# Routing stage: a tile group's router laid into the next groups' attention, layer norms moved from VectorE to ScalarE, and the first norms ahead of the key and value work

### What does this kernel compute?

```python
# x: (2, 2048, 512), context: (2, 77, 512); 16 heads of 32
x = x + xattn(context, layernorm(x), Wq, bq, Wk, bk, Wv, bv, gamma, beta)   # stage A: cross attention, then its own norm
h = layernorm(x)                      # stage B, "routing": read as (S=2, B=2048, 512)
ln1 = layernorm(h, ln1_weight, ln1_bias)
q, k, v = split(ln1 @ qkv_weight.T)   # 16 query heads, 4 key/value heads
attn_out = causal_attention(q, k, v)  # over S = 2 positions: row 0 sees one key, row 1 sees two
hidden = h + attn_out @ proj_weight.T
ln2 = layernorm(hidden, ln2_weight, ln2_bias)
probs = softmax(ln2 @ router_weight.T)        # 16 experts
top_p, top_i = top_k(probs, 2)
# position of each entry in its expert = running count over all tokens; 640 entries per expert are kept
h2 = gelu(buf[ln2 rows] @ moe_w1.T) @ moe_w2.T     # stage C, "experts"
x = x + hidden + scatter(h2 * top_p)
x = x + crossing(layernorm(x), context)            # stage D, unchanged
x = x + tree_ffn(x)                                # stage E, unchanged
```

### Which lines change?

In stage A the VectorE norms the first tiles before it takes the keys and values out of PSUM, and spreads the key and value work behind the first three groups. In stage B the second layer norm becomes one ScalarE activation a tile, without weight and bias; these are applied after the transpose, per column block, four activations a tile, and again for the gathered rows of stage C. The logits are copied from PSUM by ScalarE; `choice` and `slots` are done a turn later, the indirect writes two turns later still in the GpSimd program. With two keys the queries and the router of the turn before are interleaved on TensorE, and VectorE reads the second keys and values straight from PSUM.

```diff
@@ -671,6 +673,8 @@
                         pe.wait_ge(S["a_zfree"], 2 * HALF + 2)
                     with pe.Fori(0, QUADS) as g:
                         queries(b, g)
+                    if b == 0:
+                        pe.wait_ge(S["kv_ready"], 1)
                     scores(b, 0, 0)
...
@@ -720,9 +727,9 @@
                     pe.wait_ge(S["b_lhi"], fourth(n, u))
                     pe.wait_ge(S["b_llo"], fourth(n, u))
                     if u == 0 and n:
-                        pe.wait_ge(S["b_kv"], fourth(n - 1, 3))
-                        if n >= 2:
-                            pe.wait_ge(S["b_scat"], n - 1)
+                        taken_out(n - 1, 3)
+                        if n >= 3:
...
@@ -794,20 +804,31 @@
                 for n in range(TURNS):
                     if n == WTURNS:
                         pe.wait_ge(S["w_split"], 3)
-                    for two in ((0, 1), (2, 3)):
-                        for u in two:
-                            keys_values(n, u)
-                        if second_key(n):
-                            for u in two:
-                                queries(n, u)
-                    if n:
-                        for u in range(WIDE):
-                            second_normed_out(n - 1, u)
+                    keys_values(n, 0)
+                    keys_values(n, 1)
+                    if second_key(n):
+                        queries(n, 0)
+                        second_normed_out(n - 1, 0)
+                        second_normed_out(n - 1, 1)
+                        queries(n, 1)
+                        second_normed_out(n - 1, 2)
+                        second_normed_out(n - 1, 3)
+                        keys_values(n, 2)
+                        keys_values(n, 3)
                         router(n - 1)
+                        queries(n, 2)
+                        queries(n, 3)
+                    else:
+                        keys_values(n, 2)
+                        keys_values(n, 3)
+                        if n:
+                            for u in range(WIDE):
+                                second_normed_out(n - 1, u)
+                            router(n - 1)
                     for u in range(WIDE):
                         attended_out(n, u)
-                        if n and u == 1:
-                            positions(n - 1)
+                    if n >= 2:
+                        positions(n - 2)
...
@@ -828,7 +850,7 @@
 
                     pe.wait_ge(S["m_rows"], 16 * CT * (e + 1))
                     if t >= 2:
-                        pe.wait_ge(S["m_xlo"], CT * e + (t - 1))
+                        pe.wait_ge(S["m_xw"], CT * e + (t - 1))
                     transposes(pe, psS[:, t % 2, :], m_rows[:, t, :], "m_xT")
...
+                def second_normed(n, u):
+                    act.wait_ge(S["b_rstd3"], n + 1)
+                    act.wait_ge(S[f"b_l2st{u}"], 16 * (n + 1))
+                    nc.scalar.activation(b_l2[u][:], b_h2[u][:], ACT.Identity, bias=b_rs3[:, 3, u:u + 1], scale=b_rs3[:, 1, u:u + 1]).then_inc(S["b_l2"], 1)
+
+                def weighted(n, u):
+                    act.wait_ge(S["b_l2T"], fourth(n, u))
+                    if n:
+                        act.wait_ge(S["b_lg"], n)
+                    for c in range(KC):
+                        at = slice(c * P, (c + 1) * P)
+                        last = nc.scalar.activation(b_l2T[u][:, at], turned(u)[:, at], ACT.Identity, bias=b2_col[:, c:c + 1], scale=w2_col[:, c:c + 1])
+                    last.then_inc(S["b_l2c"], 1)
+
+                def logits_out(n):
+                    act.wait_ge(S["b_lg"], n + 1)
+                    nc.scalar.copy(r_logits[:], logits_bank).then_inc(S["b_lgc"], 1)
 
...
                 for n in range(TURNS):
-                    for u in range(WIDE):
-                        keys_values(n, u)
-                        if u and n + 1 < TURNS:
-                            normed(n + 1, u - 1)
                     if n:
-                        route(n - 1)
-                    if n + 1 < TURNS:
-                        normed(n + 1, WIDE - 1)
+                        for u in range(WIDE):
+                            second_normed(n - 1, u)
+                            if n >= 2 and u == 1:
+                                route_exps(n - 2)
                     if second_key(n):
+                        weighted(n - 1, 0)
+                        weighted(n - 1, 1)
+                        if n + 1 < TURNS:
+                            normed(n + 1, 0)
+                        weighted(n - 1, 2)
+                        weighted(n - 1, 3)
+                        if n + 1 < TURNS:
+                            for u in (1, 2, 3):
+                                normed(n + 1, u)
+                        logits_out(n - 1)
                         act.wait_ge(S["b_sc"], n - WTURNS + 1)
                         nc.scalar.activation(b_sc[:], b_sc[:], ACT.Tanh, scale=0.5 * ATT_SCALE * UNSCALE).then_inc(S["b_e"], 1)
-                    if n:
-                        route_exps(n - 1)
-                    for u in range(WIDE):
-                        attended_high(n, u)
+                        for u in range(WIDE):
+                            attended_high(n, u)
+                    else:
+                        for two in (0, 1):
+                            keys_values(n, 2 * two)
+                            keys_values(n, 2 * two + 1)
+                            normed(n + 1, two)
+                        if n:
+                            for u in range(WIDE):
+                                weighted(n - 1, u)
+                        attended_high(n, 0)
+                        if n:
+                            logits_out(n - 1)
+                        for u in (1, 2, 3):
+                            attended_high(n, u)
+                        normed(n + 1, 2)
+                        normed(n + 1, 3)
                     if n + 1 < TURNS:
                         for u in range(WIDE):
                             normed_high(n + 1, u)
-                route(TURNS - 1)
+                for u in range(WIDE):
+                    second_normed(TURNS - 1, u)
+                route_exps(TURNS - 2)
+                for u in range(WIDE):
+                    weighted(TURNS - 1, u)
+                logits_out(TURNS - 1)
                 route_exps(TURNS - 1)
 
             def act_experts(act):
                 def rows_high(e, t):
                     act.wait_ge(S["m_xT"], CT * e + (t + 1))
-                    nc.scalar.activation(m_xT_hi[:, :, t * P:(t + 1) * P], psS[:, t % 2, :].rearrange("p (c n) -> p c n", c=KC), ACT.Copy, scale=ROW_SCALE).then_inc(S["m_xhi"], 1)
+                    for c in range(KC):
+                        at = slice(c * P, (c + 1) * P)
+                        last = nc.scalar.activation(m_rows[:, t, at], psS[:, t % 2, at], ACT.Identity, bias=b2_col[:, c:c + 1], scale=w2_col[:, c:c + 1])
+                    last.then_inc(S["m_xw"], 1)
+                    act.wait_ge(S["m_xw"], CT * e + (t + 1))
+                    nc.scalar.activation(m_xT_hi[:, :, t * P:(t + 1) * P], m_rows[:, t, :].rearrange("p (c n) -> p c n", c=KC), ACT.Copy, scale=ROW_SCALE).then_inc(S["m_xhi"], 1)
 
...
+                    dve.wait_ge(S["kv_made"], 1)
+                    steps.did(nc.vector.tensor_tensor(kT, psS[:, :, 0:BATCH * CTX], bk_col[:].unsqueeze(2).broadcast_to([P, KC, BATCH * CTX]), ALU.add))
+                    for b in range(BATCH):
+                        steps.did(nc.vector.tensor_tensor(v_f[b], psP[0:CTX, b, :], bv_row[:], ALU.add))
+                    steps.settle()
+                    nc.vector.memset(wait_sink[:], 0.0).then_inc(S["kv_made"], 1)
...
@@ -1466,6 +1536,8 @@
                         t = 4 * g + m
                         last = dve_normalize(a_z[:, m, :], X[:, t, :], a_mv[:, m, 0:1], a_norm[:, t:t + 1] if isinstance(t, int) else a_norm[:, bass.ds(t, 1)])
                     last.then_inc(S["a_h"], 4)
+                    if between:
+                        between()
                     for m in range(4):
                         dve.wait_ge(S["a_hhi"], 4 * g + (b * HALF + m + 1))
...
-                        steps.loop(g, 4)
-                        queries(b, g)
-                    steps.end(QUADS - 1)
-                    steps.loop(0, 0)
-                    dve.wait_ge(S[f"tiles_in{QUADS - 1}"], 16 * (b + 1))
-                    queries(b, QUADS - 1)
+                    if b == 0:
+                        dve.wait_ge(S["const"], 16 * len(CONSTS))
+                        for g in range(QUADS):
+                            dve.wait_ge(S[f"tiles_in{g}"], 16)
+                            queries(0, g, first_weights if g == 0 else None)
+                            if g < 2:
+                                key_blocks(g)
+                            if g == 2:
+                                values_guarded()
```

(150 more changed lines are left out.)

92 lines of the change are left out of this document (47 added, 45 removed).

### Where does the old version spend its time?

One profiled execution on the slowest core, in us unless ns is written; L12 is line 12 of the kernel. 1 busy time (PEld: TensorE's weight loads), 2 busy tenths in 40 slices (PEclk: granted clock), 3 DMA queues, 4 the chain that ended last, 5 costly groups with the idle time before them and its releaser, 6 DMA issues. The chain is left out here.

```text
span 2902.1 us, 37177 instructions
## 1 busy us (share of the span) xinstructions
PE 2527.4 (87%) x13866; PEld 1535.6 (53%) x13866; DVE 1372.5 (47%) x2472; ACT 940.4 (32%) x1366; POOL 661.1 (23%) x739
## 2 busy tenths in 40 slices
PE   4896888557784699999999999979869999999999
PEld 3685677345553456556556566655324444444444
DVE  4366356356775344444444444244574434444443
ACT  1342333333221334434434434053232222222222
POOL 0145225445343222222222222110220000000000
PEclk8897878667786799999999999989989999999999
DMA  4002000122111434334433443231340000000000
GB/s 152 0 15 73 32 13 0 58 73 88 44 40 48 174 98 138 117 98 136 127 94 129 123 104 95 80 117 69 138 155 1 29 30 30 1 30 30 29 15 15
DMA packets 75392, 206.02 MB, mean 71 GB/s; under 512 B 16284, under 2 KB 16668, under 8 KB 69147
## 3 DMA queue, kind: packets, MB, share of 16 engines
q1 hardware_dynamic: 55322, 168.87, 15.9%
q0 software_dynamic: 19968, 35.77, 6.0%
HBM read 152.07 MB, written 58.87 MB: 73 GB/s over the span
## 5 line engine op out<-in xcount | busy, mean ns | idle before, releaser
L369 PE MATMUL psP<-m_xT_hi,w_hi 128*128 128x320 f16 x1024 | 306.9, 300 | 1.6 <-DVE m_xT_lo L1758 1.6
L370 PE MATMUL psP<-m_xT_hi,w_lo 128*128 128x320 f16 x1024 | 306.9, 300 | 0.0
L371 PE MATMUL psP<-m_xT_lo,w_hi 128*128 128x320 f16 x1024 | 306.9, 300 | 0.0
L1378 ACT ACTIVATE e_act<-psP,bin_col 128x512 f32<-128x512 f32 x128 | 88.0, 688 | 502.9 <-DVE e_dec L2019 278.3
L369 PE MATMUL psS<-w_hi,m_hT_hi 128*128 128x512 f16 x640 | 242.6, 379 | 0.0
L370 PE MATMUL psS<-w_hi,m_hT_lo 128*128 128x512 f16 x640 | 242.6, 379 | 0.0
L371 PE MATMUL psS<-w_lo,m_hT_hi 128*128 128x512 f16 x640 | 242.6, 379 | 0.0
L1766 DVE SCALAR_TENSOR_TENSOR w_lo<-w_raw,w_hi 128x512 f16<-128x512 f32 x128 | 88.6, 692 | 264.9 <-ACT w_hi L1256 264.9
L369 PE MATMUL psP<-e_xT_hi,win_hi 128*128 128x512 f16 x512 | 196.1, 383 | 6.3 <-issue 6.0
L1245 ACT ACTIVATE m_act<-psP 128x640 f32<-128x640 f32 x128 | 90.1, 704 | 340.1 <-PE psP L371 340.1
L369 PE MATMUL psS<-wout_hi,e_mT_hi 128*128 128x512 f16 x512 | 194.8, 380 | 4.9 <-DVE e_mT_lo L2028 4.9
(11 more groups left out here) (390 smaller groups left out, 5165.2 us busy)
## 6 DMA issues: line engine op xcount, KB each, us to landing
w_raw<-in_L_ffn_moe_w_dram SPq DMA_DIRECT2D x32, 2048.0 KB, 7.9
d_X<-resid SPq DMA_DIRECT2D x16, 1024.0 KB, 5.7
X<-in_x_dram SPq DMA_DIRECT2D x8, 1024.0 KB, 12.4
ln2rows<-b_l SPq DMA_DIRECT2D x32, 256.0 KB, 2.0
resid<-X SPq DMA_DIRECT2D x32, 256.0 KB, 2.6
x<-d_X SPq DMA_DIRECT2D x32, 256.0 KB, 2.0
e_x<-x SPq DMA_DIRECT2D x8, 1024.0 KB, 5.4
out_dram<-e_x SPq DMA_DIRECT2D x8, 1024.0 KB, 4.2
```

Of the source, the lines that this page charges most:

```text
L369: pe.matmul(out, lhs_hi, rhs_hi, start=first, stop=False)
L370: pe.matmul(out, lhs_lo, rhs_hi, start=False, stop=False)
L371: return pe.matmul(out, lhs_hi, rhs_lo, start=False, stop=last)
L1378: nc.scalar.activation(e_act[c % 2][:], bankU(c), ACT.Silu, bias=bin_col[:, c:c + 1], scale=UNSCALE).then_inc(S["e_act"], 1)
```

### How long did it take before?

| what | before |
|---|---|
| median of 3 runs | 2897.78 us |
| profiled execution, its own time | 2904.15 us |
| its span | 2902.1 us |
| granted TensorE clock, mean | 0.913 of full |
| PE busy | 2527.4 us (87%) |
| DVE busy | 1372.5 us (47%) |
| ACT busy | 940.4 us (32%) |
| POOL busy | 661.1 us (23%) |
| PE busy in 0 to 80 us (stage A begins) | 62.5 of 80 us |
| PE busy in 600 to 680 us (stage B, one key) | 47.4 of 80 us, clock 0.67 |
| PE busy in 760 to 840 us (stage B, two keys) | 62.0 of 80 us, clock 0.83 to 0.85 |
| PE busy in 1000 to 1200 us (stage C) | all of it, clock 1.00 |

### What was expected?

Where the change acts, the prediction took chains crossing engines, not a full engine, to bound the kernel. Start -15, one-key turns -15, two-key turns -30 and writes given back +9 make -51 us: 2847 us, between 2815 and 2872.

### What happened to the run time?

New time over old: 0.989, so faster.

The changed kernel takes 2869.52 us (median of 4 runs, 2865.16 to 2871.05), the kernel before 2898.02 us beside it (median of 4 runs). The ratio is 0.989, 95% interval 0.9857 to 0.9923. The profiled execution took 2868.41 us, its span is 2866.6 us, 35.5 less than the profiled span of before; the four runs of the kernel before differ by up to 12 us (13 later ones by 19), and the medians are 28.5 apart.

The account below looks back on a forecast made before the run.

Parts of the forecast that it names:

- Start: Stage A: norms ready when the key products end, ending TensorE's 22.2 us wait for the first normed tiles; 15 us gained.
- One-key turns: Stage B, turns 1 to 3: choice, positions and slots leave the router-to-projection path of 6.4 us; about 5 us each, 15 us.
- the sentence that counted nothing for the layer norm: One-key turns: ScalarE still waits for the first layer norm's statistics ahead of the weighting, so no gain is counted.
- Two-key turns: Stage B, four turns: half the queries fill the mostly idle 12.8 us router-to-projection gap; about 7.5 us each, 30 us gained.
- End of the stage: End of stage B: the last turns' indirect writes queue three deep on GpSimd, delaying the experts' first gather about 9 us.
- The forecast's way to a slower kernel: Stage C: TensorE waits for four more ScalarE activations per row tile, 88 us lost, about 2935 us; not expected.

### Why the prediction had the right direction and range, and where its steps missed

The measured 2869.5 us lies inside the forecast range of 2815 to 2872, near its slow end; the forecast of 2847 counted on 51 us, and 28.5 came (35.5 between the profiled spans). That the time fell inside the range is in part luck: with the gain of the two-key turns as it was measured and the other terms as they were forecast, the sum would have been 2874.7 us, outside; gains at the start and in the one-key turns that were larger than forecast made up for it. The main cause of what was gained is twofold. Norming the first tiles ahead of the key and value work ended a TensorE wait of 22.2 us; with that order alone put back the kernel took 2887.5 us instead of 2869.5. And taking the choice of experts and the slot counting out of the way between router and projection, with the layer norm off VectorE, cut each of three one-key turns by 6.7 us. The main cause of what was missing is that the two-key turns gained 2.1 us instead of 30.

**Start, forecast 15 us: right in mechanism, too small.** The first maxima of the attention scores came 22.0 us earlier, and 20.0 us of them went when the order was put back. The forecast charged the splitting of the query weights and two evictions from PSUM to the new path. The splitting (27.9 to 30.2 us) runs while TensorE still makes keys and values, until 30.1 us; only the evictions stay on the path, 2.4 us of waiting.

**One-key turns, forecast 5 us each, together 15: 6.7 each, together 20.0.** The forecast took the choice of experts and the counting of slots off the path between router and projection, and that was right: with both put back turns 2 and 3 grew by 4.9 us (2.65 with the choice alone). What failed is the sentence that counted nothing for the layer norm. VectorE's norm work with two operands in SBUF had slowed GpSimd's row of small operations on the first layer norm's statistics, for which ScalarE waits; the row takes 6.55 us beside such work and 4.44 without, and giving VectorE the same amount of work again made turn 1 longer by 2.2 us. The Trainium skill, SBUF — State Buffer, "Who interferes with whom", states that a VectorE instruction with two SBUF inputs contends with a GpSimd instruction that reads SBUF; the trace agrees, with 0.61 us for a GpSimd operation that takes 0.20 alone. The weighting that the change added to ScalarE (5.67 us for the sixteen activations of a turn, where copies took 1.05 us for two tiles) took none of this back: ScalarE norms only two tiles ahead of it instead of three, and from the end of GpSimd's row to the router there are 7.3 us, as before.

**Two-key turns, forecast 7.5 us each, together 30: 2.1 in all.** This is the step that failed. The forecast took half of the queries to fill the gap of 12.8 us between router and projection, called it mostly idle, let choice and slots leave the chain and left a wait of 5 to 6 us for the scores. The wait that is left was near: 4.2 us on the scores, 6.5 us with two shorter ones. What was wrong is how much stood there before: of the 12.8 us TensorE waited 8.7 us and worked in the rest, so this gap could give 2.2 us a turn and not 7.5. And the gap isn't tied to the router: its chain begins with the scores, and these need the last queries. Before, all queries stood ahead of the router, so its 3.6 us hid scores and tanh, and what the gap showed was the choice. After, the router stands ahead of the last queries and hides nothing, and the gap shows the scores: TensorE waits 4.2 us behind the last queries. In turn 5, from the end of the last of TensorE's work ahead of the gap to the projection are 10.7 us (12.8 before), and that work ends 1.2 us later (TensorE waits 1.1 us for the weighting, where 0.3 us stood). With all queries put ahead of the router again, the choice still deferred, the wait fell to 1.7 us and the four turns by 13.4 us, 10 us of them from this wait; the kernel took 2851.4 us. What stands against that order: the attended values are written into the buffer that the router reads, and whoever swaps the two must make VectorE wait for the router, or find another buffer.

**End of the stage, forecast 9 us lost: 11.5 lost, but not as it was told.** The forecast blamed three groups of indirect writes queued on GpSimd. Issuing one of them a turn earlier moved the last write by 0.9 us only. The products that count the slots of turn 6 stand behind the last router on TensorE, these slots are ready 18.4 us after the statistics of the last turn, and two groups of some 10 us follow, with a landing between them: 6.4 us later than before. The other 5.1 us come behind the last write, nearly all between the gathered rows' first transposes and the experts' first product (7.9 us before, 12.5 after): there ScalarE weights five tiles with nothing to hide it, as the trace reads; no run took the weighting out. The forecast had priced this activation of 128x128 at 0.27 us, from one without operands for scale and bias; with both it took 0.46 us in the experts. The Trainium skill, ScalarE: Activation LUTs, "What ACT_TABLE_LOAD costs", gives 186 ns plus 0.833 ns a column plus about 93 ns for each such operand, an estimate of 479 ns by that page; the trace agrees, with a mean of 473 ns for the 112 in the turns of stage B.

**The forecast's way to a slower kernel, TensorE waiting for ScalarE's extra activations in the experts, 88 us lost: it did not happen.** From the experts' first product to the end the trace has 1929.8 us, before 1930.6; TensorE is busy throughout, though ScalarE rose from 16.5 us (315.3 in 765 us) to 21.5 us (429.9 in 800 us) of work in each 40.

What stays open: what the clock has to do with the two-key turns. The granted clock there has a mean of 0.88 of full speed after and 0.84 before, a mix of the levels 1.2 and 2.4 GHz. Yet TensorE was busy for 162.2 us of these turns after and for 159.0 before, so less busy time is not what the higher mean brought, and no run held the clock fixed. The 2.1 us themselves are no more than these turns vary by: in six kernels that have them alike they take 192.5 to 195.4 us together, against 197.3 in the one trace of before.

### What carries over to other kernels?

Ask of a gap not which work stands before it but which result its chain needs first, and put that result's producer as early as the work that is to cover the chain: here the router had to follow the queries to cover the scores. When work is deferred by a turn, look at what was hidden beneath it and will show in its place, and at the stage's last turn, where nothing is left to hide it. A move from VectorE to ScalarE can pay through a third engine: small GpSimd operations on a chain get shorter once VectorE stops reading two SBUF operands beside them.

### What did the runs show of the hardware that was not expected?

- GpSimd's operations on 128x4 took 0.20 us alone and beside a VectorE operation with one input, but 0.41 to 0.62 us beside VectorE's two-operand work on 128x512; the power of -0.5 took 1.04 us, and 1.39 to 1.42 us beside such work.
- An activation of 128x128 from PSUM with column operands for scale and bias lasted 0.46 us in the experts (median) and 0.47 us in stage B (mean), and sixteen in a row took 5.67 us, 0.35 us each.
- Stage A alone, unchanged in its later part, varied by up to 13 us between profiled runs (379.5 to 392.3 us from the first to the last maxima), more than several of the effects studied here; the one-key turns that no edit touched repeated within 0.1 us, the two-key turns within 3 us for the four.
